# A graph layer on one core: out-projection, second norm, gate, routing and scatter joined into one stage by tiles; experts written out

**Profile.** One profiled execution on the slowest core, in us unless ns is written; L12 is line 12 of the kernel. 1 busy time (PEld: TensorE's weight loads), 2 busy tenths in 40 slices (PEclk: granted clock), 3 DMA queues, 4 the chain that ended last, 5 costly groups with the idle time before them and its releaser, 6 DMA issues. The chain is left out here.

```text
span 1181.8 us, 22987 instructions
## 1 busy us (share of the span) xinstructions
PE 974.0 (82%) x5857; PEld 736.4 (62%) x5857; DVE 778.7 (66%) x1479; ACT 460.2 (39%) x1146; POOL 618.7 (52%) x639
## 2 busy tenths in 40 slices
PE   3988757988988988988988988988988049999996
PEld 2766535665665665665665665656878038888885
DVE  4526336888888888888888888752452217777775
ACT  1312202444444444444444444452112026665563
POOL 4522356777777777777777777601230522222232
PEclk9998978999999999999999999886985559999998
DMA  6452676777777667677677777503332213454430
GB/s 217 154 109 105 206 249 197 206 211 229 213 221 223 199 204 233 203 219 222 206 215 224 211 212 225 166 1 108 108 100 100 92 51 99 114 141 130 107 77 2
DMA packets 90855, 192.36 MB, mean 163 GB/s; under 512 B 18100, under 2 KB 46393, under 8 KB 90750
## 3 DMA queue, kind: packets, MB, share of 16 engines
q0 software_dynamic: 41200, 120.02, 35.8%
q1 hardware_dynamic: 47268, 68.63, 18.3%
q10 hardware_dynamic: 2282, 2.37, 0.6%
HBM read 166.08 MB, written 28.66 MB: 165 GB/s over the span
## 5 line engine op out<-in xcount | busy, mean ns | idle before, releaser
L868 POOL DMA_INDIRECT kv<-kv_tab,index x440 | 465.4, 1058 | 154.1 <-issue 132.9
L1202 PE MATMUL ps_acc<-weighted,hot 128*128 128x264 f32 x880 | 296.1, 444 | 9.1 <-ACT weighted L937 2.3
L943 ACT ACTIVATE accq<-ps_acc x441 | 172.4, 391 | 321.2 <-PE ps_acc L1206 228.1
L1151 PE MATMUL ps_q<-accq,hotT 128*128 x1320 | 192.7, 289 | 67.0 <-issue 20.5
L1151 PEld LDWEIGHTS ps_q<-accq,hotT 128*128 128x128 bf16 x1320 | 126.8, 99 | 114.9 <-issue 75.8
L1202 PEld LDWEIGHTS ps_acc<-weighted,hot 128*128 128x128 f32 x880 | 139.5, 199 | 56.9 <-issue 35.8
L1088 DVE TENSOR_TENSOR prod<-kv,ps_q 128x1024 f32<-128x1024 f32 x110 | 133.9, 1217 | 43.3 <-issue 25.6
L1620 POOL DMA_INDIRECT out_dram<-yb,token x32 | 51.1, 1596 | 170.3 <-DVE yb L1814 170.3
L1024 DVE TENSOR_TENSOR weighted<-kv,probs 128x1024 f32<-128x1024 f32 x110 | 133.9, 1217 | 8.3 <-PE ps_acc L1206 5.2
L1096 DVE TENSOR_REDUCE scores<-prod 128x32 f32<-128x1024 f32 x110 | 133.2, 1211 | 2.9
L1206 PE MATMUL ps_acc<-ident 128*128 128x2 bf16 x440 | 74.5, 169 | 1.2 <-ACT accq L943 0.7
(11 more groups left out here) (295 smaller groups left out, 1585.1 us busy)
## 6 DMA issues: line engine op xcount, KB each, us to landing
w_raw<-in_L_ffn_w_dram SPq DMA_DIRECT2D x16, 1024.0 KB, 5.3
rel_wide<-rel_rows SPq DMA_DIRECT2D x28, 512.0 KB, 5.8
kv<-kv_tab,index POOLq DMA_INDIRECT x440, 4.1
xnT_rows<-xnT_now SPq DMA_DIRECT2D x25, 256.0 KB, 2.3
kv_tab<-kv SPq DMA_DIRECT2D x25, 256.0 KB, 2.0
xT<-xnT_rows SPq DMA_DIRECT2D x25, 256.0 KB, 2.7
x_buf<-kv SPq DMA_DIRECT2D x8, 520.0 KB, 7.9
xb<-x_buf SPq DMA_DIRECT2D x8, 520.0 KB, 4.9
```

The source lines that it names most:

```text
L868: pool.indirect_dma_start(kv[:, BS * g % RING + m, :], None, kv_tab, bass.IndirectOffsetOnAxis(ap=index[:, g // BC % 2, column:column + 1] ...
L943: act.activation(t["acc"][:, tile, :], ps_acc[:, bank, 0:W], ACT.Copy).then_inc(flushed, 1)
L1151: last = pe.matmul(ps_q[:, m, :], hotT[:, g % BODY, m * P:(m + 1) * P], t["q3"][:, bass.ds((steps[m] >> 4) + part * D, D)], start=(part == ...
L1202: pe.matmul(ps_acc[:, bass.ds(bank, 1), 0:W], hot[:, (at.first - SUM) % 2, m * P:(m + 1) * P], weighted[:, (at.first - SUM) % 2, m, :], st ...
```

**Old kernel.**

- time, median of 3 runs: 1182.94 us (1181.19 to 1189.39)
- the profiled execution, its own time: 1183.58 us
- its span in the profile: 1181.8 us
- mean granted TensorE clock: 0.908
- TensorE busy: 974.0 us (82%)
- VectorE busy: 778.7 us (66%)
- GpSimd busy: 618.7 us (52%)
- ScalarE busy: 460.2 us (39%)

**Task.**

```python
xn = layernorm(x)
x = x + gnn(xn) + mix(xn)     # edge attention with W_out on [xn, message]; linear attention
h = layernorm(x)
# ffn(h): top-1 routing, capacity C = ceil(1.25 * N / X)
logits = h @ gate_w + gate_b
probs = softmax(logits);  idx = argmax(probs);  prb = probs[idx]
one_hot = one_hot(idx, X)
pos = (cumsum(one_hot, axis=0) * one_hot).sum(-1) - 1
kept = pos < C
buf[idx, pos] = h             # dropped past C
hmid = relu(buf @ w1 + b1)    # per expert
ybuf = hmid @ w2 + b2
y = nan_to_num(ybuf[idx, min(pos, C - 1)] * (prb * kept))
out = x + y
```

**Patch.** The sublayer stage and the expert stage become one, late_stage. The gate's columns are multiplied into the weights: mix_rhs @ gate_w, wo_msg @ gate_w and out_bias @ gate_w are formed once at the end of the edge stage, and stand as 8 more columns beside each weight (16 beside mix_rhs, of which 8 carry xn @ gate_w). So a tile's product brings the gate's columns of the raw sum with it, and the logits follow from them, the tile's mean and its reciprocal deviation, with no turned h. For that the first norm's mean and deviation are kept, and x is read again from HBM by tiles; x1 shares its memory with the messages' accumulator. The routing runs for groups of five tiles: 10 small VectorE instructions form logits two tiles after the group's end, 8 choose the expert a tile later, and 9 give the rows at the fifth tile, with the running counts carried from group to group. ScalarE normalises the tiles in two instructions each, and GpSimd scatters a tile at a time between the messages, from tile 13 on; 15 tiles can be scattered before the loop has ended, 10 after. The first expert's weights are loaded while the loop runs. The eight experts are written out without loops. The high part of w2 has two buffers and is made in the second half of an expert, where before it was made among the hidden chunks, and the cleaning of a result tile stands one tile behind its bias.

```diff
-            "wo_msg": keep("wo_msg", [P, KD, D]),
-            "mix_rhs": keep("mix_rhs", [P, KD, D]),
-            "out_bias": keep("out_bias", [P, D]),
+            "wo_msg": keep("wo_msg", [P, KD, D + z.X]),
+            "mix_rhs": keep("mix_rhs", [P, KD, D + 2 * z.X]),
+            "out_bias": keep("out_bias", [P, D + z.X]),
+            "gate": keep("gate", [P, KD, z.X]),
+            "gate_sum": keep("gate_sum", [P, z.X]),
+            "mean1": keep("mean1", [P, z.NB]),
+            "std1": keep("std1", [P, z.NB]),
         }
         t["issued"] = sem("issued")
-        t["x1"] = keep("x1", [P, z.NP + 1, D])
-        t["stats2"] = keep("stats2", [P, z.NP, 6])
+        xacc = keep("xacc", [P, (z.NP + 1) * z.W])
+        t["x1"] = xacc[:, 0:(z.NP + 1) * D].rearrange("p (n d) -> p n d", d=D)
+        t["acc"] = xacc[:, :].rearrange("p (n c) -> p n c", c=z.W)
+        t["acc_rest"] = xacc[:, z.NB * z.W:]
+        t["past_x"] = xacc[:, (z.NP + 1) * D:]
...
-            sublayer_stage(nc, z, t, xnT_rows)
-
-        expert_stage(nc, z, t, gate_w, gate_b, w1, b1, w2, b2, x_buf, out)
+
+        late_stage(nc, z, t, x, xnT_rows, gate_b, w1, b1, w2, b2, x_buf, out)
...
+                         BATCHES + 1: lambda: take_turned(),
+                         BATCHES + 2: lambda: mix_copy(8, [(t["mix_rhs"][:, :, D:D + X], gate_mix),
+                                                           (t["wo_msg"][:, :, D:D + X], gate_wo),
+                                                           (t["gate_sum"][:, :], gate_all),
+                                                           (bias_col[:, :], bias_turned),
+                                                           (t["mix_rhs"][:, :, D + X:D + 2 * X], t["gate"][:, :, :])]),
+                         BATCHES + 3: lambda: mix_copy(9, [(t["out_bias"][0:1, D:D + X], gate_bias)])}
...
+                def gate_turns():
+                    pe.wait_ge(prod_done, BATCHES)
+                    for k in range(KD):
+                        for row, w in ((k, t["mix_rhs"]), (KD + k, t["wo_msg"])):
+                            for j in range(KD):
+                                last = pe.transpose(ps_q[:, row, j * P:(j + 1) * P], w[:, j, k * P:(k + 1) * P],
+                                                    t["ident"][:, :])
+                    last.then_inc(mix_pe, 1)
+
+                def gate_products():
+                    pe.wait_ge(mix_act, 8 + KD)
+                    for m in range(2):
+                        for j in range(KD):
+                            out_cols = gate_cols[:, (m * KD + j) * X:(m * KD + j + 1) * X]
+                            for k in range(KD):
+                                pe.matmul(out_cols, prod[:, m * KD + k, j * P:(j + 1) * P], t["gate"][:, k, :],
+                                          start=(k == 0), stop=(k == KD - 1))
+                    for k in range(KD):
+                        pe.matmul(gate_all, t["ones"][:, :], t["gate"][:, k, :], start=(k == 0), stop=(k == KD - 1))
+                    for k in range(KD):
+                        last = pe.transpose(bias_turned[:, k:k + 1], t["out_bias"][0:1, k * P:(k + 1) * P],
+                                            t["ident"][0:1, 0:1])
+                    last.then_inc(mix_pe, 1)
+
...
+                mixes = {0: mix_gk, 1: mix_vk, 2: mix_fc, 3: mix_q, 4: clear_banks, BATCHES + 1: gate_turns,
+                         BATCHES + 2: gate_products, BATCHES + 3: gate_of_bias}
...
+    AHEAD, MSGS = 8, 3
+    GROUPS = [(a, min(a + 5, NB)) for a in range(0, NB, 5)]
+    WX, WG = D + 2 * X, D + X
...
+                    if n == NB - AHEAD:
+                        load_w1(0)
+                        load_w2(0)
...
+                sp.wait_ge(scattered, 16 * NB)
+                load_rows(0)
                 sp.wait_ge(w1_split, 2)
                 load_w1(1)
-
-                sp.wait_ge(scattered, 16 * NB)
-                for slot in range(2):
-                    load_rows(slot, slot)
...
+                load_rows(1)
+                for e in range(X - 1):
+                    sp.wait_ge(w2_split, 2 * (e + 1))
+                    load_w2(e + 1)
+                    if e + 2 < X:
+                        sp.wait_ge(w1_split, 2 * (e + 2))
                         load_w1(e + 2)
...
+                        sp.wait_ge(y_clean, CT * (e + 1))
+                        load_b2(e + 2)
+                        load_rows(e + 2)
...
+                def roots(g):
+                    a, b = GROUPS[g]
+                    pool.wait_ge(aggregated, b)
+                    pool.tensor_scalar(var_eps[:, a:b], mv[:, a:b, 1], LN_EPS, None, ALU.add).then_inc(rooted, 1)
+                    pool.wait_ge(rooted, 2 + 2 * g)
+                    pool.tensor_tensor(rstd[:, a:b], var_eps[:, a:b], minus_half[:, a:b], ALU.pow).then_inc(rooted, 1)
+
+                def scatter(n):
+                    pool.wait_ge(routed, 1 + [n < b for _, b in GROUPS].index(True))
+                    pool.wait_ge(h_ready, 2 * (n + 1))
+                    pool.wait_ge(ready, 10)
+                    pool.sem_inc(issued, 1)
                     pool.indirect_dma_start(x_buf, bass.IndirectOffsetOnAxis(ap=to_row[:, n:n + 1], axis=0),
                                             h[:, n, :], None, bounds_check=X * CAP_ROWS - 1,
                                             oob_is_err=False).then_inc(scattered, 16)
...
+                sent = 0
+                for n in range(2, NB):
+                    message(n)
+                    g = group_that_ended(n, 3)
+                    if g is not None:
+                        roots(g)
+                    allowed = max((b for a, b in GROUPS if b + 8 <= n), default=0)
+                    if sent < allowed:
+                        scatter(sent)
+                        sent += 1
+                pool.memset(hid[:, :, CAP:CAP_ROWS], 0.0).then_inc(pad_zero, 1)
+                while sent < GROUPS[-2][0]:
+                    scatter(sent)
+                    sent += 1
+                pool.wait_ge(out_done, NB)
+                pool.memset(hid_hi[:, :, CAP:CAP_ROWS].bitcast(F32), 0.0).then_inc(pad_zero, 1)
+                for g, (a, b) in enumerate(GROUPS):
+                    if b + 3 >= NB:
+                        roots(g)
+                while sent < NB:
+                    scatter(sent)
+                    sent += 1
+
...
+                def normalise(n):
+                    g = [n < b for _, b in GROUPS].index(True)
+                    act.wait_ge(centred, g + 1)
+                    act.wait_ge(in_x1, n + 1)
+                    act.activation(h[:, n, 0:D], x1[:, n, :], ACT.Identity, bias=minus_mean[:, n:n + 1]).then_inc(h_ready, 1)
+                    act.wait_ge(rooted, 3 + 2 * g)
+                    act.wait_ge(h_ready, 2 * n + 1)
+                    act.activation(h[:, n, 0:D], h[:, n, 0:D], ACT.Copy, scale=rstd[:, n:n + 1]).then_inc(h_ready, 1)
...
-                        if f in (1, 2):
-
-                            if f == 1:
-                                act.wait_ge(y_done, i * 2 * CT + (j * CT + 1))
-                                act.wait_ge(w2_in, i * 32 + 16 * (j + 1))
-                            high_w2(f - 1)
...
+                    scale_y(e, 0)
+                    if e + 1 < X:
+                        act.wait_ge(w2_in, 16 * (e + 2))
+                    for q in range(1, CT):
+                        if e + 1 < X and q <= 2:
+                            high_w2(e + 1, q - 1)
+                        scale_y(e, q)
...
+                def take_out(n):
+                    dve.wait_ge(out_done, n + 1)
+                    if n < NB - 1:
+                        dve.wait_ge(tile_in[n % AHEAD], 32 * (n // AHEAD + 1))
+                    else:
+                        dve.wait_ge(last_in, 16)
+                    old = x_in[:, n % AHEAD, :] if n < NB - 1 else x_last[:, :]
+                    dve.tensor_tensor(x1[:, n, :], old, ps_o[:, n % 2, 0:D], ALU.add).then_inc(in_x1, 1)
+                    dve.tensor_copy(raw[:, n, :], ps_o[:, n % 2, D:WX]).then_inc(evac, 1)
+
+                def statistics(n):
+                    dve.wait_ge(in_x1, n + 1)
+                    dve.bn_stats(stats[:, n, :], x1[:, n, :]).then_inc(ln2, 1)
+
+                def aggregate(n):
+                    dve.wait_ge(ln2, n + 1)
+                    dve.bn_aggr(mv[:, n, :], stats[:, n, :]).then_inc(aggregated, 1)
...
+                def to_logits(g):
+                    tiles = slice(*GROUPS[g])
+                    lg = logits[:, tiles, :]
+                    dve.wait_ge(aggregated, tiles.stop)
+                    dve.tensor_scalar(minus_mean[:, tiles], mv[:, tiles, 0], -1.0, None, ALU.mult).then_inc(centred, 1)
+                    dve.wait_ge(evac, tiles.stop)
+                    c.add(dve.tensor_tensor(mean_step[:, tiles], t["mean1"][:, tiles], mv[:, tiles, 0], ALU.subtract))
```

(173 more changed lines are left out.)

709 lines of the change are left out of this document (305 added, 404 removed).

**After the run.**

| | before | changed |
|---|---|---|
| median | 1182.07 us (1175.99 to 1189.39) | 1136.24 us (1132.37 to 1141.09) |
| span of the profiled execution | 1181.8 us | 1135.0 us |

What follows compares the result with a forecast made beforehand. It took the kernel as a serial sequence where the change acts, with TensorE full in the tile loop. Sum: 1183 - 61 (behind the loop) + 8.5 (loop) + 3 (edge stage) - 7 (experts), about 1127 us, range 1106 to 1148.

Steps and rivals of the forecast that it cites:

- the 85 us: Between sublayer loop and first expert: norm, turning and gate products, routing chain and 25 scatters, all on the path.
- those 24 us: Behind the loop: last group's statistics to rows about 11 us, five scatters 6.4, landing 2, reading back 3.7.
- the routing chain: Before the change, between gate products and first scatter: 10 us, with the first scatter at about 922.
- the loop's price: Tile loop: extra columns, a copy and aggregation per tile, and routing instructions make it 8 to 9 us longer.
- The mechanism that it named: Tile loop: about 5.5 us of small routing instructions per group bring VectorE level with TensorE; bursts hold up two-deep buffers.
- The experts: Hidden products waited 13.6 us for ScalarE making w2's high part between chunks; moving it gives back about 7 us.
- The end of the edge stage: Gate's products added at the end of the edge stage: about 3 us more.
- The strongest way to be slower: Tile loop: gaps keep clock at 0.50, 5 us per tile, ending near 1190 us; slower by over 1%: chance 0.03.

**Why the total was right and one term of it was not.**

**The main cause.** The kernel became 46 us faster above all because the serial work between the tile loop and the experts shrank: 86.7 us before (second norm, turning and gate products at half clock, one routing chain, 25 scatters one behind another) and 22.0 us after. That is 64.7 us. The prediction had 61: it took the 85 us from the chain of waits and left 24 for the last group of five, its five scatters at 1.28 us, the landing and the read. The last tile's sum was at 905.8 us and the first expert's rows were turned from 927.8.

The parts of those 24 us were off and made up for each other. The last group's row numbers were ready 8.5 us behind the last sum, not 11. But ten scatters stand behind the loop, not five: those of the group before were still being issued, one about every 1.28 us, so that the last group's five began only at 916.35, 2.0 us after their row numbers, and took 5.6 us from the first start to the last; 2.1 us to land and 3.7 to read back followed. The reading of the kernel before had a small slip as well: its last scatter started at 954.56 and not at 953.28, so the first was at 923.4 and the routing chain took 11 us, not 10.

What made it shrink can be split by a run. With the same kernel routing all 25 tiles in one group behind the loop, the stretch took 53.1 us, so 33.6 us came from carrying the gate's columns through the weights and from the joined stage, and 31.1 us from routing and scattering in groups of five. The groups lost nearly all of that again in the tile loop: routing in one group the kernel took 0.9596 of the time before, in groups of five 0.9612. What is left as the net gain is the gate's columns with the joined stage, and the experts.

**The step that failed: the loop's price.** The prediction put the tile loop 8 to 9 us longer. It became 27.9 us longer, 94.0 instead of 66.1. The mechanism that it named, bursts of small VectorE instructions on buffers two deep, was there in part: with the routing taken out of the loop (and the normalising and the scatters with it), and all extra columns, loads and copies left in, the loop took 65.5 us. Two things in the step were wrong.

The first is the clock. The step counted each burst once, as the time that TensorE waits. But behind a burst TensorE ran on at half speed. Tiles from the changed kernel's timeline (start us, us of six products, engine, line, written and read, number):

```profile
874.22 0.92 PE L1974 MATMUL ps_y<-hid_lo,hid_hi 128*128 128x272 f32 x6
876.52 0.91 PE L1974 MATMUL ps_y<-hid_lo,hid_hi 128*128 128x272 f32 x6
...
880.53 1.56 PE L1974 MATMUL ps_y<-hid_lo,hid_hi 128*128 128x272 f32 x6
...
885.62 1.70 PE L1974 MATMUL ps_y<-hid_lo,hid_hi 128*128 128x272 f32 x6
...
889.78 1.56 PE L1974 MATMUL ps_y<-hid_lo,hid_hi 128*128 128x272 f32 x6
...
893.82 1.56 PE L1974 MATMUL ps_y<-hid_lo,hid_hi 128*128 128x272 f32 x6
...
897.85 1.56 PE L1974 MATMUL ps_y<-hid_lo,hid_hi 128*128 128x272 f32 x6
```

At 2.4 GHz a tile starts 2.3 us after the one before; two tiles then take 4.0 and 5.1 us, with a burst between them; and the next ones, with TensorE 100% busy from 890 us on, start about every 4.03 us, at 1.2 GHz, until the loop ends. Taken tile by tile from the tenth to the 24th, the changed kernel spent 57.8 us where 15 tiles at 2.29 us would be 34.4. Of the 23.4 us between, about 16 are tiles, or parts of tiles, at the half clock's pace of 4.03 us, and about 7 are gaps. With the 25th tile at half clock (1.7 us) and 19 tiles' extra columns (0.09 us each, 1.6 us) this is the 26.7 us by which the last 19 tiles grew; the other 1.2 us are in the first six. So the gaps and the extra columns alone were about what the prediction allowed, and the clock that fell behind the gaps cost twice as much again, some 18 us. Filler products in the gaps kept the granted clock at 0.97, where it had been 0.69, which ties the fall to the gaps; they took 4.2 us per group themselves, and the whole came out at 0.9552 of the time before, not to be told from the changed kernel's 0.9612.

The Trainium skill has this pattern in "TensorE: Matmul & The Clock Gate", section "HAM oscillation — how this bites in real kernels": a loop whose waits bring the clock down again each time, and a loss of half of the time spent at the lower clock. The trace agrees in kind, though the waits here are of 1.0 to 1.6 us each where that loop waits 3 to 5 us for a DMA. A mean clock of 0.69 over 71 us makes 44 us at half speed and so, an estimate by that page of the Trainium skill, a loss of 22 us; the tiles show some 18.

The second is what made the gaps. The prediction said that the routing would bring VectorE level with TensorE, and so it did: over the 15 tiles VectorE was busy for 36.3 us, where TensorE needs 34.4 at the full clock. A level VectorE asks for some 37 us, though, and not for 57.8; from 835 to 906 us it was busy for 43.9 of 71 us. The gaps came from the order in which waits stand in the engines' programs. ScalarE waited for a group's logits, up to 4.5 us, in front of the next message's high part; TensorE waited for the chosen experts, up to 1.3 us, in front of the next tile; and GpSimd took a group's power (1.20 us) and a scatter (1.09 us) in front of the next message, for which TensorE then waited 1.6 us. With ScalarE's exponentials one tile later the kernel took 0.9457 of the time before, with TensorE's counting product one tile later 0.9478, with both 0.9445 (1127.7, 1126.4 and 1118.7 us), against the changed kernel's 0.9612; the 15 tiles fell from 57.8 to 49.0, 46.6 and 42.0 us, without one instruction fewer on VectorE. The moves paid by the clock: TensorE's idle time in the 15 tiles was 5.8 us in the changed kernel and 8.0, 6.2 and 5.0 us in these three, while the granted clock over them rose from 0.67 to 0.90, 0.89 and 0.96. Each stretch is of one trace, and in a kernel whose only change is in the experts, with the loop as it is, the 15 tiles took 54.3 us at a clock of 0.75. The third wait, on GpSimd, was not moved; it makes 4.6 of the 5.0 us of TensorE's idle time that are left with both moves.

**The experts.** The prediction gave 7 us for moving the conversion of w2's high part out of the hidden chunks; the expert part shrank by 14.2 us. With that conversion put back the part grew by 9.2 us, so this term was named rightly and set a little low. It was taken from a row that has the products' own idle time (13.6 us); their weight loads waited 24.3 us for ScalarE before and 11.8 in the changed kernel. The other 5.0 us were not forecast; they go with the experts written out and the cleaning one tile behind, and stay undivided.

**The end of the edge stage.** The gate's products there were put at 3 us. The first product of the tile loop was 4.2 us later in the changed kernel. From the start of VectorE's last score product in the edge stage to the loop's first product there were 37.6 us before, and 40.3 to 45.8 in the changed kernel and its six variants, so 3 to 8 us more, with the spread of single traces.

**The sum.** The prediction of 1127 us was 9 us low, inside its range of 1106 to 1148. Its terms were off by 20 us one way (the loop 19, the edge stage 1) and 11 us the other (experts 7, the stretch behind the loop 4), so the total was closer than its parts, by luck.

**The strongest way to be slower**, gaps that keep the clock at 0.50, was real and came in part: some 15 of the 25 tiles ran at about 4 us, of which the first five or six had run at the half clock before the change too. It was priced as if each would, with waits on top (5 us per tile), and was held for unlikely; a part of it belonged into the likeliest case as a term of its own.

**What to carry to other kernels.**

Price a burst on another engine twice in a loop that TensorE fills: once as the gap, and once as the tiles that run behind it at the lower granted clock, at both cadences from the profile (here 2.3 and 4.0 us per tile). Before splitting work finer to hide it in a loop, look at where its waits stand in each engine's order: moving two waits by one tile gave some 17 to 20 us here (17.5 by the medians, 0.0167 by the ratios), whereas the split into groups had gained nothing over one group until then. Look at every engine that stands in the loop's path, also at the one that only prepares an operand. And look at the stretch in which one engine after another works alone: 65 of the 79 us won were there. When counting what stands behind the loop, count what the earlier groups leave in the queue as well: here ten scatters, not five.

**What the runs showed of the hardware.**

The clock's way back up varied widely. At the loop's start, with the same instructions, the first six tiles took 18.2 us in three of the variants, 20.0 and 21.9 us in two and 25.4 us in the changed kernel and in a kernel whose only change is in the experts. Behind the second fall, in a tile that began at 880.5, the changed kernel's clock did not come back up before the loop ended at 905.8, although TensorE was busy throughout from 890 to 900 us; in that other kernel with the same loop it fell behind the same wait and was back at the full clock some 10 us later. So a single trace of such a loop can be 7 us off from another.

Some VectorE instructions with two operands in SBUF lasted until a GpSimd multiplication beside them had ended. From the changed kernel's timeline (start us, us, engine, line, operation):

```profile
868.24 0.62 POOL L1567 TENSOR_TENSOR xb<-xacc,rden 128x256 f32<-128x256 f32 x1
868.25 0.68 DVE L1813 TENSOR_TENSOR ex<-ex,lane_less 128x40 f32<-128x40 f32 x1
868.96 0.20 DVE L1814 TENSOR_REDUCE choice<-ex 128x5 f32<-128x40 f32 x1
```

The same instruction (L1813) takes 0.20 us at its median and 0.68 at its longest; here it ends 0.07 us behind the multiplication. Not every overlap does this, and not only a multiplication: a neighbour (L1812 at 867.70) took 0.52 us beside an indirect DMA's issue, where others took their usual 0.20. The Trainium skill, in "GPSIMD Engine Reference", section "Specifications", says that GpSimd's SBUF interfaces are shared with VectorE, with contention for instructions that have two SBUF inputs; the trace agrees in the first two rows. The reduction in the third, with one input, started only when the multiplication had ended, so it tests nothing.

The power on GpSimd that gives the reciprocal deviation took 1.20 us for five columns and, in the kernel that routes in one group, 4.38 us for 25.
